# Eight experts on every token against 23 blocks of tokens grouped by expert

**Profile.** The page is one execution under the profiler, slowest core; times in us unless marked ns, Lnnn a source line. Parts: engine busy times, 40 slices in busy tenths (PEclk is TensorE's granted clock), DMA queues, the critical chain, the costliest instruction groups (busy, mean ns, idle before and its releaser), DMA issues.

```text
span 140.3 us, 1980 instructions
## 1 busy us (share of the span) xinstructions
PE 118.0 (84%) x548; PEld 92.9 (66%) x548; DVE 113.0 (81%) x286; ACT 72.3 (52%) x147; POOL 84.8 (60%) x91
## 2 busy tenths in 40 slices
PE   6469779869787866988399999998999999999950
PEld 5248558538676554955378888885887888888740
DVE  1577898989978967999995799489997749489993
ACT  0332764437727575486265952743564366554610
POOL 0382299678558555938569276745593753988330
PEclk9955999999999999999869999999999999999999
DMA  3899012420400000000003950000000693000012
GB/s 101 279 353 391 22 21 94 123 99 5 112 2 2 0 0 0 5 2 0 0 0 95 314 194 0 5 0 0 0 0 5 211 277 117 0 2 0 0 75 75
DMA packets 5946, 10.45 MB, mean 75 GB/s; under 512 B 928, under 2 KB 1824, under 8 KB 5936
## 3 DMA queue, kind: packets, MB, share of 16 engines
q1 hardware_dynamic: 5072, 9.47, 20.6%
q10 hardware_dynamic: 864, 0.87, 1.9%
HBM read 9.78 MB, written 0.56 MB: 74 GB/s over the span
## 4 chain that ended last, share of the span: by engine, by line
PE 46%; DVE 21%; POOL 14%; issue 8%; DMA 4%; ACT 3%; POOLq 1%; SPq 1%; DVEq 0%; ACTq 0%
PE bank L781 13%; PE bank L783 13%; PE bank L782 13%; POOL ex_lo L326 5%; DMA cx<-ctx_in 4%; POOL hid_lo L362 3%; POOL rstd L319 3%; PE bank L792 3%; DVE y L477 3%; DVE st L418 2%; DVE x L502 2%; DVE ab L491 2%; POOL x L333 1%; POOL emb L340 1%; DVE mv L422 1%
## 5 line engine op out<-in xcount | busy, mean ns | idle before, releaser
L362 POOL TENSOR_TENSOR hid_lo<-hid,hid_hi 128x512 fp32r<-128x512 f32 x31 | 42.3, 1384 | 23.9 <-ACT hid_hi L660 23.3
L561 DVE TENSOR_TENSOR hid<-hid,bank 128x512 f32<-128x512 f32 (+1 forms) x33 | 21.4, 664 | 8.5 <-ACT hid L721 5.2
L781 PE MATMUL bank<-xfT_hi,ex_hi 128*128 128x512 f32 x64 | 26.6, 415 | 0.7 <-DVE hid L561 0.6
L660 ACT ACTIVATE hid_hi<-hid 128x512 fp32r<-128x512 f32 (+1 forms) x33 | 19.9, 616 | 13.0 <-DVE hid L561 9.0
L721 ACT ACTIVATE hid<-bank 128x512 f32<-128x512 f32 (+1 forms) x33 | 19.1, 581 | 14.1 <-PE bank L783 12.8
L783 PE MATMUL bank<-xfT_hi,ex_lo 128*128 128x512 f32 x64 | 25.8, 402 | 0.0
L782 PE MATMUL bank<-xfT_lo,ex_hi 128*128 128x512 f32 x64 | 25.8, 402 | 0.0
L319 POOL TENSOR_TENSOR rstd<-ve,mhalf 128x2 f32<-128x2 f32 x16 | 11.3, 708 | 21.5 <-DVE ve L424 21.4
L326 POOL TENSOR_TENSOR ex_lo<-raw,ex_hi 128x512 fp32r<-128x512 f32 (+1 forms) x16 | 16.7, 1052 | 1.4 <-ACT ex_hi L660 1.4
L586 DVE TENSOR_TENSOR acc<-acc,pall 128x512 f32<-128x512 f32 (+1 forms) x17 | 16.3, 960 | 0.7
L781 PEld LDWEIGHTS bank<-xfT_hi,ex_hi 128*128 128x128 f32 x64 | 12.5, 195 | 4.3 <-DVE hid L561 1.0
(11 more groups left out here) (100 smaller groups left out, 203.1 us busy)
## 6 DMA issues: line engine op xcount, KB each, us to landing
pall<-p_dram SPq DMA_DIRECT2D x16, 256.0 KB, 5.5
raw<-experts_in SPq DMA_DIRECT2D x8, 384.0 KB, 4.9
x<-x_in SPq DMA_DIRECT2D x4, 128.0 KB, 4.3
cx<-ctx_in SPq DMA_DIRECT2D x2, 256.0 KB, 5.9
w<-w_in SPq DMA_DIRECT2D x2, 256.0 KB, 6.2
pos<-pos_in ACTq DMA_DIRECT2D x1, 256.0 KB, 5.6
wa<-wa_in SPq DMA_DIRECT2D x1, 256.0 KB, 6.3
rows<-rows_in ACTq DMA_DIRECT2D x1, 256.0 KB, 6.5
```

Source lines behind the costliest of these rows:

```text
L362: pool.tensor_tensor(hid_lo[:, s, :], hid[:, s, :], f32(hid_hi[:, s, :]), ALU.subtract).then_inc(hidlo_done, 1)
L561: dve.tensor_tensor(hid[:, u % HID_SLOTS, cut], hid[:, u % HID_SLOTS, cut], bank[H2_BANK[u % 2]][:, cut], ALU.mult).then_inc(hid_done, 1)
L660: return act.activation(dst, src, ACT.Copy)
L781: pe.matmul(dst, w_hi, m_hi, start=first, stop=False)
```

**Old kernel.**

- time, median of 3 runs (lowest to highest): 142.99 us (142.0 to 143.14)
- the profiled execution's own span: 140.3 us
- busy: PE, DVE, POOL, ACT: 118.0, 113.0, 84.8, 72.3 us
- busy from 40 to 50 us: PE, DVE: 7.80, 9.14 us
- busy from 110 to 120 us: PE, DVE: 10.00, 6.63 us
- DVE groups L424, L436, L444, L449, L604, L614, busy in sum: 16.6 us
- POOL groups L326 (low parts of weights), busy: 16.8 us
- moved by DMA: 10.45 MB

**Reference program.**

```python
def _aft_local(emb, wq, bq, wk, bk, wv, bv, wo, bo, pos_bias):     # B, T, D = 4, 256, 128
    q = emb @ wq + bq
    k = emb @ wk + bk
    v = emb @ wv + bv
    mask = |t - j| < 32
    w = pos_bias * mask
    ek = jnp.exp(k - jnp.max(k, axis=1, keepdims=True))
    ew = jnp.exp(w - jnp.max(w, axis=1, keepdims=True))
    num = jnp.einsum('tj,bjd->btd', ew, ek * v)
    den = jnp.einsum('tj,bjd->btd', ew, ek)
    return (jax.nn.sigmoid(q) * num / den) @ wo + bo
def _L0_xattn_ref(x, pos_encod, ...):                              # HID = 512
    emb = x + pos_encod
    a = _layer_norm(_aft_local(emb, ...) + emb, gamma, beta)
    ff = jax.nn.relu(a @ w1 + b1) @ w2 + b2
    return _layer_norm(ff + a, gamma, beta)
def _L0_ffn_ref(x, w12, w3, gate_w):                               # 8 experts, H = 256
    scores = jnp.einsum('btd,ed->bte', x, gate_w)
    topk_scores, topk_idx = jax.lax.top_k(scores, 2)
    topk_probs = jax.nn.softmax(topk_scores, axis=-1)
    total_probs = sum over the two of one_hot(topk_idx, 8) * topk_probs[..., None]
    h12 = jnp.einsum('btd,ehd->bteh', x, w12)
    h1, h2 = (h12[..., :H], h12[..., H:])
    hidden = jax.nn.silu(h1) * h2
    expert_out = jnp.einsum('bteh,edh->bted', hidden, w3)
    return jnp.sum(total_probs[..., None] * expert_out, axis=-2)
x = x + jnp.tanh(g_xattn[0]) * _L0_xattn_ref(_layernorm(x), ctx_1024, ...)
x = x + jnp.tanh(g_ffn[0]) * _L0_ffn_ref(_layernorm(x), L0_ffn_w12, L0_ffn_w3, L0_ffn_gate_w)
```

**Modification.** Each token's two (token, expert) pairs are rows of 130 words: 128 normalized features, the share, and the number of the output row. A running count of picks per expert, made with matmuls, gives each pair its place in its expert's region of device memory. GpSimd scatters the rows there (16 indirect DMAs), after that memory was filled with blank rows. VectorE works out a list of 23 blocks of 128 rows, five from the counts after three batches and 18 from those after four; SyncE reads a block's row number, and TensorE its weight offset, from that list into a register. A block is loaded, transposed, multiplied in plain f32 with its expert's weights, weighted, and scattered to the tokens' output rows (23 indirect DMAs); these are loaded again and added to x. In the attention stage TensorE adds the residuals and the biases into PSUM by products with the identity and with a row of ones, the context arrives already transposed, and the layer norms' small operations move to GpSimd and ScalarE. The split into high and low parts is gone, each engine has an order of its own, and the output leaves token-major.

```diff
+BLOCKS = TOP * N // P + E - 1
+EARLY = -(-(TOP * (B - 1) * T - E * (P - 1)) // P)
+LATE = BLOCKS - EARLY
+ROW = D + 2
...
+            sp.wait_ge(blank_set, 2)
+            sp.dma_start(xg_dram.rearrange("(p g f) d -> p g (f d)", p=P, f=FILL),
+                         blank[:, :, :].rearrange("p f d -> p (f d)").unsqueeze(1)
+                         .broadcast_to([P, (SPARE + P) // P // FILL, FILL * ROW])).then_inc(xg_blank, 16)
             for e in range(E):
...
+            sp.wait_ge(early_done, 1)
+            sp.wait_ge(x_out, 16 * TOP * TPB * (B - 1))
+            for i in range(BLOCKS):
+                if i == EARLY:
+                    sp.wait_ge(late_done, 1)
+                    sp.wait_ge(x_out_last, 16 * TOP * TPB)
+                at = sp.value_load(block_at[0:1, 0, i:i + 1], min_val=0, max_val=SPARE)
+                sp.dma_start(xg[:, i, :], xg_dram[bass.ds(at, P), :]).then_inc(ld_xg[i], 16)
+            sp.wait_ge(y_out, 16 * BLOCKS)
+            for c in range(0, B, 2):
+                sp.dma_start(yl[:, :, tok(c), :], y_rows[:, :, tok(c), :]).then_inc(ld_y[c], 16)
+            for c in range(B):
+                sp.wait_ge(sum_done, TOP * (c + 1))
+                sp.dma_start(out[:, tok(c), :], x[:, tok(c), :]).then_inc(out_done, 16)
+            sp.wait_ge(out_done, 16 * B)
...
-            def split_low(e, part):
-                cut = (slice(0, 2 * EH), slice(2 * EH, EXPERT_COLS))[part]
-                pool.wait_ge(whi_done, e + 1)
-                pool.tensor_tensor(ex_lo[:, e, cut], raw[:, e % RAW_SLOTS, cut], f32(ex_hi[:, e, cut]),
-                                   ALU.subtract).then_inc(wlo_done, 1)
...
+            def place_rows(j):
+                b, i, k = j // (TPB * TOP), j // TOP % TPB, j % TOP
+                if j == 0:
+                    pool.wait_ge(dest_set, 1)
+                    pool.wait_ge(xg_blank, 16)
+                pool.wait_ge(xf_done, TPB * (b + 1))
+                pool.wait_ge(pw_done, TOP * (b + 1))
+                pool.wait_ge(slot_done, b + 1)
+                pool.indirect_dma_start(
+                    out=xg_dram[:, :], out_offset=bass.IndirectOffsetOnAxis(ap=slot[:, b, k, i:i + 1], axis=0),
+                    in_=xrow[:, TPB * b + i, k, :], in_offset=None, bounds_check=SPARE - 1, oob_is_err=False,
+                    compute_op=ALU.bypass).then_inc(x_out_last if b == B - 1 else x_out, 16)
+            def return_rows(i):
+                pool.wait_ge(yrow_done, i + 1)
+                pool.indirect_dma_start(
+                    out=y_dram[:, :], out_offset=bass.IndirectOffsetOnAxis(ap=xg[:, i, D + 1:D + 2].bitcast(U32), axis=0),
+                    in_=yrow[:, i, :], in_offset=None, bounds_check=TOP * N - 1, oob_is_err=False,
+                    compute_op=ALU.bypass).then_inc(y_out, 16)
...
-            def ln_x_plus_ctx(b):
-                dve.wait_ge(rstd_done[0], b + 1)
-                for i in range(TPB):
-                    t = TPB * b + i
-                    dve.tensor_scalar(emb[:, t, :], x[:, t, :], mean(0, t), inv(0, t),
-                                      ALU.subtract, ALU.mult).then_inc(xn_done, 1)
-                if b % 2 == 0:
-                    dve.wait_ge(ld_cx[b // 2], 16)
-                dve.wait_ge(xn_done, TPB * (b + 1))
-                dve.tensor_tensor(emb[:, tok(b), :], emb[:, tok(b), :], cx[:, tok(b), :],
-                                  ALU.add).then_inc(emb_done, 1)
...
-            def last_hidden_low():
-                s = (UNITS - 1) % HID_SLOTS
-                for i, cut in enumerate(parts(UNITS - 1)):
-                    dve.wait_ge(hidhi_done, UNITS + i)
-                    dve.tensor_tensor(hid_lo[:, s, cut], hid[:, s, cut], f32(hid_hi[:, s, cut]),
-                                      ALU.subtract).then_inc(last_lo_done, 1)
...
+            def place(b):
+                dve.wait_ge(place_ready, b + 1)
+                dve.tensor_tensor(placed[:, b, :, :, :], chosen[:, b, :, :, :],
+                                  places(b).rearrange("p (t e) -> p t e", e=E).unsqueeze(1)
+                                  .broadcast_to([P, TOP, TPB, E]), ALU.mult).then_inc(placed_done, 1)
+                dve.wait_ge(placed_done, b + 1)
+                with nc.allow_low_precision(reason="row numbers are whole"):
+                    dve.tensor_reduce(slot[:, b, :, :], placed[:, b, :, :, :], AX.X, ALU.add).then_inc(slot_done, 1)
...
+            def early_list():
+                dve.wait_ge(place_ready, B - 1)
+                dve.tensor_tensor(f_ge[:, :, :], by_expert(counts(B - 2)),
...
+                dve.wait_ge(f_done, 8)
+                dve.tensor_tensor(block_at[:, :, 0:EARLY], f_to[:, :, :],
+                                  tab(K_AT, 2 * LATE).rearrange("p (k i) -> p k i", k=2)[:, :, 0:EARLY],
+                                  ALU.add).then_inc(early_done, 1)
...
+            def hidden(i):
+                dve.wait_ge(silu_done, i + 1)
+                dve.tensor_tensor(hid[:, i % 2, :], hid[:, i % 2, :], bank[H_BANK[i % 2]][:, EH:2 * EH],
+                                  ALU.mult).then_inc(hid_done, 1)
+            def copy_hidT(i):
+                dve.wait_ge(hidT_ready, i + 1)
+                if i >= 2:
+                    dve.wait_ge(out_ready, i - 1)
+                dve.tensor_copy(hidT[:, i % 2, :, :], bank[HT_BANK][:, 0:EH].rearrange("p (c s) -> p c s", c=ECH)) \
+                   .then_inc(hidT_done, 1)
...
+            for c in range(B):
+                dve.wait_ge(ld_y[c], 16)
+                for k in range(TOP):
+                    if k:
+                        dve.wait_ge(sum_done, TOP * c + 1)
+                    dve.tensor_tensor(x[:, tok(c), :], x[:, tok(c), :], yl[:, k, tok(c), :], ALU.add).then_inc(sum_done, 1)
...
+            def copy_xgT(i):
+                act.wait_ge(xgT_ready, i + 1)
+                if i >= 2:
+                    act.wait_ge(h_ready, i - 1)
+                copy(xgT[:, i % 2, :], bank[XT_BANK][:, 0:P]).then_inc(xgT_done, 1)
+            def silu(i):
+                act.wait_ge(h_ready, i + 1)
+                if i >= 2:
+                    act.wait_ge(hidT_ready, i - 1)
+                act.activation(hid[:, i % 2, :], bank[H_BANK[i % 2]][:, 0:EH], ACT.Silu).then_inc(silu_done, 1)
+            def weigh(i):
+                act.wait_ge(out_ready, i + 1)
+                act.activation(yrow[:, i, :], bank[Y_BANK[i % 2]][:, 0:D], ACT.Copy,
+                               scale=xg[:, i, D:D + 1]).then_inc(yrow_done, 1)
...
+            def residual(b, i, srcT, row):
+                dst = bank[AUX[b]][:, P * i:P * i + P]
+                pe.matmul(dst, srcT[:, b, P * i:P * i + P], ident[:, :], start=(i == 0), stop=False)
+                pe.matmul(dst, ones[0:1, :], rows[0:1, row, :], start=False, stop=False)
+            def emb_plus_bo(b):
+                if b == 0:
+                    pe.wait_ge(ld_rows, 16)
+                    pe.wait_ge(ones_done, 1)
+                pe.wait_ge(kv_done, b + 1)
+                for i in range(TPB):
+                    residual(b, i, embT, R_BO)
...
-                    product(bank[banks[u % 2]][:, :], ex_hi[:, e, cut], ex_lo[:, e, cut],
-                            xfT_hi[:, tokens], xfT_lo[:, tokens]).then_inc(ready, 1)
...
+            def count(b):
+                if b == 0:
+                    pe.wait_ge(ld_table, 16)
+                    pe.wait_ge(ld_below, 16)
+                width = TPB + 1
+                at = bank[MAIN[b]]
+                pe.matmul(at[:, T:T + width * E], ones[:, :], tab(K_START, E).unsqueeze(1).broadcast_to([P, width, E]),
+                          start=True, stop=False)
+                for t in range(TPB * b):
+                    pe.matmul(at[:, T:T + width * E], ones[:, :],
+                              picks[:, t, :].unsqueeze(1).broadcast_to([P, width, E]), start=False, stop=False)
+                pe.wait_ge(picks_done, b + 1)
+                for i in range(TPB):
+                    pe.matmul(at[:, T + (i + 1) * E:T + width * E], ones[:, :],
+                              picks[:, TPB * b + i, :].unsqueeze(1).broadcast_to([P, TPB - i, E]), start=False, stop=False)
+                pe.matmul(places(b), below[:, :], picks[:, tok(b), :], start=False, stop=True).then_inc(place_ready, 1)
+            def transpose_block(i):
+                if i == 0:
+                    pe.wait_ge(place_ready, B - 1)
+                pe.wait_ge(ld_xg[i], 16)
+                if i:
+                    pe.wait_ge(xgT_done, i)
+                pe.transpose(bank[XT_BANK][:, 0:P], xg[:, i, 0:D], ident[:, :]).then_inc(xgT_ready, 1)
+            weights = {}
+            def expert_in(i):
+                if i == 0:
+                    pe.wait_ge(ld_ex, 16 * E)
+                    pe.wait_ge(early_done, 1)
+                if i == EARLY:
+                    pe.wait_ge(late_done, 1)
```

(174 more changed lines are left out.)

630 lines of the change are left out of this document (315 added, 315 removed).

**Estimate beforehand.** It followed the chain through attention, routing and TensorE's blocks: last x1 at 58 us, late blocks from about 78, 43 us for 18 blocks to 121, about 11 of tail, sum 132 us; predicted 131 us, range 119 to 146.

**After the run.** Slower: a run takes 6.4% more time than it did.

The kernel takes 151.0 us after the change (150.6 to 153.7), against 142.9 us before. The ratio on record is 1.064, with a 95% interval from 1.054 to 1.074; the two medians divide to 1.057. The profiled execution spans 148.9 us, 8.6 us more than the 140.3 us before. The executions of one kernel fall into a fast and a slow group, so the times of the experiments are medians of the fast ones and are set against 150.7 us, the median of the fast ones of the kernel after. Each ratio is to the kernel before as timed beside that experiment; its median lay between 141.7 and 142.9 us, so a difference in us is good to about 1 us.

A forecast was written before the change was run, and what follows sets the result against it.

The forecast's parts named there:

- The last x1 at 58 us: End of the attention stage: with work leaving VectorE and GpSimd, the last batch's x1 comes at 58 us, before about 71.
- 16.6 us of work that VectorE would lose: Attention stage: weight splits, residual additions and scaling work leave VectorE and GpSimd, 16.6 us of it in VectorE groups.
- The five early blocks: Between attention and experts: five blocks fit into the wait for routing and transfers, before late blocks start at about 78 us.
- 20 us for the late blocks: Routing of the last batch: x1 at 58 us, slots at about 69, two dependent transfers, late blocks from about 78.
- The pace: Expert blocks on TensorE: products and transposes 2.05 us, register loads 0.35 allowed, so 2.4 us a block.
- the 18 of the forecast: Expert stage: the 18 late blocks, startable only after all four batches are routed, take 43 us, to 121 us.
- The tail: After the last block: its tail, scatter, load back, sums and store are three more transfers, about 11 us.
- The path to a slower kernel: Expert blocks: TensorE's or SyncE's queue waits out a register load, about 3.4 us each, 150 us; slower by over 1%: 0.17.

**Why the prediction was wrong.**

Forecast were 131 us (119 to 146), faster; measured were 151.0 us for 142.9 us before, about 6% slower.

**The main cause: the last batch left the attention stage 18.3 us later than forecast.** The last x1 (the output of that stage, from which the routing of the last tokens starts) was put at 58 us and came at 76.3 us. Two parts of the change hold it back, to which the forecast gave no time in that stage: the products that TensorE takes over, which it did not count, and the routing of each batch, which it named without a price. Each is shown by a kernel that lacks it. With the residual and bias products left out, the last x1 came at 67.2 us and the kernel took 141.7 us, 9.0 us less than the kernel after (150.7 us in the same count). With the routing left out (rows and list of blocks come from inputs) and the products kept, it came at 67.0 us and the kernel took 131.4 us, 19.2 us less. The two shifts, 9.1 and 9.3 us, add up to the error; as no kernel lacks both, that they add up so exactly is not shown.

**What grouping saves, its routing and its tail use up.** Before, TensorE had 294 expert products at about 0.23 us each, 67 us by estimate; after, 23 blocks take 43.9 us (91.8 to 135.7 us), 23 us less. But the routing costs 19.2 us, as the kernel without it shows. About half lies in the attention stage (the 9.3 us above), and half is the wait behind it: from the last x1 to the first expert product 15.5 us pass, and 5.3 us where the routing is given. Before, the first expert product started at 58.6 us, while the attention stage still ran; after, at 91.8 us. So the last product ends at 135.7 us, for 136.4 us before, and the saving is gone. Behind it the result makes a second trip through device memory: 13.2 us from the last product to the end of the span, for 3.9 us before. These 9.3 us are about the 8.6 us by which the two profiled spans differ. The price of the tail is read from the two traces; no run is without it. Even with no additions at all the grouped kernel took 1.001 times the time of the kernel before.

**The additions on TensorE cost 9.0 us in their place** (141.7 us without any, 150.7 us with them), and the one-row shape of the bias products is most of that: with each bias as a product over all 128 rows the kernel took 143.5 us, 7.2 us less, which is 1.008 times the kernel before (1.001 to 1.016). Eight stretches, 0.66 us shorter each, make 5.3 us of it. With the additions back on VectorE and GpSimd the kernel took 148.1 us, 4.6 us more than with full bias products. That holds for the order that this study gave GpSimd, in which 4.3 us of additions stand in one piece in the chain of waits.

Point by point:

- The last x1 at 58 us: this step failed, and with it the sum. It was derived from 16.6 us of work that VectorE would lose, as if VectorE set the pace. VectorE had been the busier engine there before (9.14 of 10 us from 40 to 50 us, TensorE 7.80), but TensorE was close behind and was handed the additions; after, it is busy for 10.00 of those 10 us, and VectorE for 3.77. The sum had no term for these products. It priced scores and counts behind the last x1 alone, where those of the earlier batches stand in TensorE's order ahead of the last batch. How much of the 9.3 us that the routing costs there is the half clock from 61 us, the runs do not settle. With products of zeros in TensorE's gaps and the clock at 1.00 from 60 to 80 us the last x1 came at 74.5 us, 1.8 us earlier, but in that kernel the clock was at 0.50 from 56 to 58 us instead.
- The five early blocks were to fit into the wait for the routing. They did not: the last of their rows were scattered at 84.3 us and landed at 86.6 us, behind the last batch's norms in GpSimd's queue. The first expert product came 15.5 us after the last x1, where the forecast had 20 us for the late blocks, and all 23 then ran in one row.
- The pace: 2.05 us a block from rows, plus 0.35 us for register loads, was too slow; the blocks came at 1.79 us, and the register loads, for which the forecast had no row, cost TensorE nothing that shows. 23 blocks at the true pace took as long as the 18 of the forecast, 43.9 and 43 us. Two errors cancelled, by luck.
- The tail: 11 us forecast, 13.2 us measured. The forecast did not set it against the 3.9 us that it replaces.
- The path to a slower kernel was named wrong: it had each block wait for a register load, 3.4 us a block. No queue did. The time of 150 us that it gave came true by another way, which is luck.

By milestones the sum closes: 18.3 us late at the last x1, 4.5 us less to the first block, 0.7 us more for the blocks, 2.2 us more for the tail; the forecast's 132 us and these 16.7 make 148.7, and the profiled span is 148.9 us.

The clock is a part of it, not the cause. With products of zeros in TensorE's gaps the clock was at 1.00 from 68 to 82 us (0.50 without them), and the first block was transposed 1.1 us earlier. The kernel's four executions lie from 145.2 to 149.7 us, so the gain there is open, between 1 and 5.5 us. Beside the additions on VectorE and GpSimd the same filling gave 1.9 us (148.1 to 146.2 us). None of these kernels is as fast as the kernel before. The Trainium skill ("TensorE: Matmul & The Clock Gate", section "Why this matters for your kernels") advises against idle gaps between bursts of products because throughput drops after them. The trace agrees in part: the clock fell behind stretches in which TensorE was busy for 2.47 of 4 us (56 to 60 us) and 3.09 of 4 us (64 to 68 us). But it stayed at 0.50 from 72 to 76 us with TensorE busy throughout, and before the change it was at 1.00 from 48 to 52 us with 2.42 of 4 us busy.

**What to carry to other kernels.**

Routing that saves products pays only for what is left after the work and the wait that it inserts. Before grouping work by data, follow one item of the last batch from its score through count, scatter, landing and load to the first product (18.3 us here from the last feed-forward product), look for what the routing of earlier batches puts ahead of the last batch on each engine (9.3 us here), and ask what the engine that ends the stage does meanwhile. When work is moved between engines, take the bound of the stage with the moved work in it: TensorE, busy for 7.8 of 10 us before, was busy for all 10 with eight stretches of 1.5 us added. A bias through a product with one row between full products costs more than its columns: give it the full shape.

**What the runs showed of the hardware.**

- Full and one-row f32 products of 128 columns in turn start 0.41 us apart, full ones 0.22 us apart, at the same granted clock of 1.00; with one shape the weight load starts 0.11 us ahead of its product, with two at the same moment.
- An indirect scatter of 128 rows of 520 bytes holds GpSimd's queue for about 0.98 us (about 0.3 us between two), and its data land 2.3 us after it starts. 23 returns of 512-byte rows took 22.5 us of GpSimd and stayed hidden behind blocks of 1.79 us each: the last began 1.9 us after the last product ended. In the kernel to which the routing was given, it began 5.4 us after it.
- Reading an offset into a register in front of each block left no mark on TensorE's pace of 1.79 us a block. On SyncE, 1.0 us passes from the last landing to the first block's load, and 1.1 us more to the second's.
